# First stage of a hybrid block: diagonal scores move to another PSUM bank, state sums to the head of TensorE's slot

## The reference, cut to the stage that is changed

The block is four stages: gated linear attention, a feed-forward part with FP4 rounding, softmax attention, the feed-forward part again. Only the first one is changed.

## Time and profile before

| | before |
|---|---|
| time, median of 3 | 614.82 us |
| profiled execution, its own time | 612.88 us |
| its span on the slowest core | 610.8 us |
| TensorE matmul busy | 508.7 us (83%) |
| VectorE busy | 416.7 us (68%) |
| ScalarE busy | 257.3 us (42%) |
| GpSimd busy | 263.2 us (43%) |
| granted TensorE clock of that core | 0.89 |

### The profile page before, as it was taken

One profiled execution on the slowest core, in us unless ns is written; L12 is line 12 of the kernel. 1 busy time (PEld: TensorE's weight loads), 2 busy tenths in 40 slices (PEclk: granted clock), 3 DMA queues, 4 the chain that ended last, 5 costly groups with the idle time before them and its releaser, 6 DMA issues. The chain is left out here.

```text
span 610.8 us, 9162 instructions; the slowest of 8 cores (607.3 to 610.8 us)
## 1 busy us (share of the span) xinstructions
PE 508.7 (83%) x3010; PEld 332.9 (54%) x3010; DVE 416.7 (68%) x981; ACT 257.3 (42%) x591; POOL 263.2 (43%) x397
## 2 busy tenths in 40 slices
PE   3566988988886788999989769999999986889985
PEld 3455877877764455555645534444444324556653
DVE  2779888778863679866307767888678731688871
ACT  3434436525353212124647615556566783212211
POOL 3677777767862375865623100000000111376432
PEclk9677668767997889999879888999999998889998
DMA  8900000000002100000000000000000000000000
GB/s 229 249 18 1 1 2 0 1 3 1 0 2 50 20 0 2 0 1 0 1 0 2 1 1 3 3 2 1 2 2 2 2 2 0 2 9 9 18 18 17
DMA packets 8117, 10.29 MB, mean 17 GB/s; under 512 B 963, under 2 KB 7622, under 8 KB 8006
## 3 DMA queue, kind: packets, MB, share of 16 engines
q1 hardware_dynamic: 8070, 9.71, 6.1%
HBM read 8.59 MB, written 1.05 MB: 16 GB/s over the span
## 5 line engine op out<-in xcount | busy, mean ns | idle before, releaser
L2030 DVE TENSOR_REDUCE att_maxes<-att_MX 128x1 f32<-128x512 f32 (+3 forms) x192 | 93.7, 549 | 22.2 <-PE att_MX L2167 15.7
L2142 ACT ACTIVATE att_PT<-att_ST 128x512 f32<-128x512 f32 (+3 forms) x192 | 83.2, 492 | 38.6 <-PE att_ST L2200 27.4
L2164 PE MATMUL att_MX<-att_KT,att_QT 128*128 128x512 bf16 (+3 forms) x192 | 61.4, 340 | 7.2 <-DVE att_maxes L2030 3.4
L2197 PE MATMUL att_ST<-att_QT,att_KT 128*128 128x512 bf16 (+3 forms) x192 | 61.3, 332 | 2.6 <-ACT att_PT L2142 2.3
L2105 POOL TENSOR_TENSOR x_all<-x_all,att_w_bo 128x256 f32<-128x256 f32 x8 | 5.8, 724 | 125.0 <-DVE x_all L2065 124.8
L705 PE MATMUL ffn_shared_ps<-wdT,ffn_hqT 128*128 128x256 f32 x192 | 52.2, 418 | 1.9 <-ACT ffn_hqT L562 1.9
L705 PEld LDWEIGHTS ffn_shared_ps<-wdT,ffn_hqT 128*128 128x128 f32 x192 | 36.9, 204 | 20.1 <-issue 10.5
L601 PE MATMUL ffn_gate_ps<-wgT,ffn_xqT 128*128 128x352 f32 x128 | 44.8, 496 | 0.9 <-ACT ffn_xqT L568 0.9
L156 POOL TENSOR_TENSOR ffn_h<-ffn_h,ffn_hmagic 128x704 f32<-128x704 f32 x16 | 26.8, 1673 | 43.7 <-DVE ffn_hmagic L149 43.7
L601 PE MATMUL ffn_up_ps<-wuT,ffn_xqT 128*128 128x352 f32 x128 | 45.1, 477 | 0.0
L1017 DVE TENSOR_TENSOR gla_qq<-gla_qq,gla_prod 128x128 f32<-128x128 f32 x56 | 27.2, 486 | 24.4 <-PE gla_score_ps L1566 15.6
(11 more groups left out here) (237 smaller groups left out, 1272.1 us busy)
## 6 DMA issues: line engine op xcount, KB each, us to landing
att_KT<-const_fills SPq DMA_DIRECT2D x1, 1024.0 KB, 14.1
att_QT<-const_fills SPq DMA_DIRECT2D x1, 1024.0 KB, 6.7
out<-x_all SPq DMA_DIRECT2D x8, 128.0 KB, 1.7
x_all<-x SPq DMA_DIRECT2D x1, 768.0 KB, 10.3
att_QT<-L_ffn_w_down SPq DMA_DIRECT2D x1, 704.0 KB, 11.5
att_QT<-L_ffn_w_gate SPq DMA_DIRECT2D x1, 640.0 KB, 6.7
att_QT<-L_ffn_w_up SPq DMA_DIRECT2D x1, 640.0 KB, 8.0
gla_mask<-const_level_masks SPq DMA_DIRECT2D x1, 448.0 KB, 10.8
```

The costliest lines, as they stand in the source:

```text
L2030: VE.tensor_reduce(maxes[:, ph, hh, i % HALF_TILES, half:half + 1], MX[:, u % UNIT_RING, 0:unit_keys(i, half)[0]], AX.X, ALU.max).then_inc ...
L2142: A(PT[:, m % 2, hh, cs:QHALF], ST[:, (GROUP * m + hh) % SCORE_RING, cs:QHALF], ACT.Exp, scale=SCALE_B).then_inc(done["exp"], 1)
L2164: last = mm(MX[:, u % UNIT_RING, 0:keys], QT[:, PHASES[ph][0], h, at:at + P], KT[:, h, k_first:k_first + keys], start=True, stop=not masked)
L2197: last = mm(ST[:, n % SCORE_RING, cs:QHALF], KT[:, h, kt * P:(kt + 1) * P], QT[:, qh, h, cs:QHALF], start=True, stop=not diag)
```

```diff
-        diag_ps = score_ps[:, 0, 0:H2].rearrange("p (h n) -> p h n", h=HEADS_A)
+        diag_ps = bank2[:, 0:H2].rearrange("p (h n) -> p h n", h=HEADS_A)
...
                 pe.wait_ge(done["kk"], j + 1)
-                if j >= 1:
-                    pe.wait_ge(done["att%d" % (LATE - 1)], j)
+                pe.wait_ge(done["gate"], j + 1)
...
                 if i == LATE:
                     if j >= 1:
                         pe.wait_ge(done["att%d" % (NL - 1)], j)
+                elif i == 0:
+                    if j >= 1:
+                        pe.wait_ge(done["att%d" % (LATE - 1)], j)
                 else:
-                    pe.wait_ge(done["att_diag" if i == 0 else "att%d" % (i - 1)], j + 1)
+                    pe.wait_ge(done["att%d" % (i - 1)], j + 1)
...
                 if j >= 1:
-                    pe.wait_ge(done["gate"], j)
+                    pe.wait_ge(done["att_diag"], j)
...
+                if last and hands_on(t - 2):
+                    state_sums(t - 2, p_last)
                 if now:
                     diagonal(t, p)
...
                 if now:
                     scores(t, p, 1)
-                if last and hands_on(t - 2):
-                    state_sums(t - 2, p_last)
                 if nxt:
                     project_v(t + 1, p_next)
```

## The result

The changed kernel takes 605.32 us (median, 605.00 to 606.03) beside 615.77 us for the kernel before in the same runs: a ratio of 0.984, with a 95% interval from 0.9812 to 0.9867, so about 9.8 us less. Now and then an execution is disturbed (the cores of one die get a lower clock and the time grows by some per cent); ratios, intervals and single times of the kernel before leave such executions out, medians do not. Beside the experiments the kernel before took 611.6 to 614.4 us (14 executions); against these the gain is 6.3 to 9.1 us.

The account below looks back on a forecast made before the run. In the first stage TensorE was taken as the bound in mid-slot, at half clock, and VectorE at the head. Five slots at 3.2 us give 16 us; 614.8 - 16 is 599 us, range 590 to 608.

Parts of the forecast that it names:

- the idle time takes the state sums: Head of the slot: sums, 3.1 us at half clock, take about 1.6 us at full clock and fit into 2.15 us.
- the strongest way to no gain: Slot head: ScalarE's transposed keys, only 0.4 us early, fall behind; time stays about 614 us; within 0.5% 0.06.
- about 3 us in each of five slots: First-stage slots with state sums and idle time: 3.2 us gained in each of five, 16 us in all.
- little at the end: Last slots of the first stage, like the first ones: they were to gain little; no size given.
- The lower of these bounds: Middle of the slot: if the clock does not stay up, a slot gains the 3.1 us of sums.
- The cap of some 4 us: Middle of the slot: VectorE can give back about its 4.05 us wait, hardly more; limits gain if clock stays up.

## Why the prediction was right in its direction and too large in its size

**The main cause.** TensorE no longer stands still ahead of the diagonal, where it lost 17.4 us over seven slots before. Slots 3 to 6 of the first stage got shorter by 10.3 us (1.13, 1.00, 2.14 and 6.04), slots 7 to 9 longer by 4.4; the first stage ended at 188.0 us instead of 195.7 (medians of the cores; 5.9 of these 7.7 us are in the slots named), and the time fell from 615.77 to 605.32 us. In slot 6 the larger part is the clock of TensorE: in the kernel before, with only its idle time at the head filled by matmuls that nobody reads, slot 6 took 15.87 us instead of 19.66 (13.62 with the whole change). In slots 3 and 4 it is that the state sums left the middle of the slot: with the sums alone moved these slots took 20.10 and 20.18 us, as with the whole change, with the diagonal's bank alone changed 21.36 and 20.81, with the head only filled 20.92 and 20.90 (before: 21.21 and 21.16). In slot 5 most of the 2.14 us comes with any one of these changes: the fill alone gave 1.47, the bank alone 1.56.

**Right: the idle time takes the state sums.** They were to take 1.6 us at full clock inside the wait of 2.15 us. In the kernel after they run from 100.26 to 101.90 at a clock of 1.00, right behind level 3, and the diagonal follows at once.

**Right: the copy of the keys is no obstacle.** The forecast named a late copy on ScalarE as the strongest way to no gain. It was done at 100.04, ahead of the sums at 100.26, on the slowest core: 0.2 us to spare, and in one slot of the stage TensorE did wait for it, 0.2 us. The margin was as small as the forecast feared.

**Wrong: about 3 us in each of five slots, and little at the end.** The forecast took 3.2 us from each of five slots, 16 us in all: at least the 3.1 us of sums that leave the middle, and more if the clock stays up. The lower of these bounds failed, as it supposed that the work behind the sums would keep its speed. In these slots the half clock begins behind TensorE's wait, and the wait only moved: from the diagonal to score level 5 of the chunk before (the late chunk), 2.94 us, since the chain over VectorE and GpSimd up to the keys of that level took 7.2 us as before (7.05). So the projections of v and of the gate, 1.48 us before at full clock, took 2.91 us at half clock. On the one core that was followed through, the sums that left were worth 2.77 us, but the part behind level 5 shortened by only 0.47, and the head by 0.43. With the new wait filled by unread matmuls the clock stayed at 1.00 and slots 4 and 5 took 18.75 us instead of 20.2, though work was added; so the half clock cost each of these slots at least 1.4 us (slot 4 had fallen 2.2 us short of the forecast). With GpSimd making those keys ahead of three small operations, slots 4 and 5 took 17.00 us, and the clock stayed up as well: the new wait is what holds the slot.

**Wrong in the other direction: slot 6.** One slot gave 6.04 us, more than a third of the whole forecast, as its clock stayed at 1.00 from end to end. The cap of some 4 us that was read from VectorE's wait in an earlier slot did not hold for this one, which was at half clock for more than nine microseconds before. The slots behind it, from which the forecast took little gain but also no loss, took back 4.4 us: slot 7 was at full clock before and has 0.50 from 162 to 165 us after. That the loss goes with the clock is seen with the head only filled too, where slot 7 went from 13.96 to 15.38 us; what sets it off is open: on core 4 the clock falls in slot 7 at 159.6 us, and from 157 to 161 us TensorE has only short waits there, of 0.58, 0.73 and 0.77 us.

**Of the clock.** In these traces the clock went down behind waits of 2.15 and 2.94 us and stayed up where the same places were filled. Not every such wait did it: on core 4 of the kernel before, the clock outlasted a wait of 2.16 us that ended at 123.53 and fell at 129.5, behind one of 2.25, and with the keys of level 5 made earlier waits of 2.00 us left it at 1.00. The Trainium skill, "TensorE: Matmul & The Clock Gate", Part 1, says that the throttled clock is the default and that activity releases it, and the section "HAM oscillation — how this bites in real kernels" of the same page tells of a kernel whose every tile starts slow behind a wait. The traces here agree: 0.50 in slots 3, 4 and 5 of the changed kernel behind the new wait, 1.00 with it filled.

**What stays open.** The two parts alone took 0.9952 and 0.9936 of the time before, the whole 0.984. That is more than their sum, but the whole was compared with slower executions of the kernel before (614.29 to 616.71 us, beside the parts 611.6 to 614.4), so no joint effect of the parts is shown. With the sums alone the unchanged rest of the kernel took 2.2 us longer on six cores, for a reason that was not found. The profiled executions differ by 6.9 us (612.88 to 606.03), less than the medians, 10.4.

## What to carry to other kernels

When an idle time of TensorE is filled, look for the next thing it will wait for, and follow the granted clock from there: the stretch at half clock moves along with the wait and slows other work, so that operations taken off the path can be paid for by those behind them. A few matmuls that nobody reads, put into a wait, tell in one run whether the clock costs anything there; they must be measured too (16 took 3.79 us here where 2 were planned). Read such changes slot by slot: here 1 us in one slot, 6 in another and -2.6 in a third made up 1.6 per cent.

## What was not expected of the hardware

Filling idle time with useless work made an otherwise unchanged kernel faster: the end of the first stage came at 193.1 us instead of 195.7, and slot 6 took 3.8 us less. Unchanged code far behind a change can move too: the rest of the kernel took 413.0 us in one run and 415.3 in another with the same instructions, with stretches of lower clock in other places. And a clock that stays up in one slot was followed by one that fell in the next, so that the whole gained less than its best part.
